# A three-layer decoder block on one core: a new order of work where linear attention hands over to cross attention

## The edit

The order of the work around the hand-over is new; what is computed is the same.

- In the linear closing PE also turns batch 1's context and projects its K, ahead of the last output product; ACT copies its halves; DVE also makes K's slots of batch 0 and copies batch 1's tables ahead of the last residual sum. `round_identity` moves there too.
- Step -1 is replaced by written-out heads for PE, ACT and DVE. PE's turns of batch 0 use three PSUM places (`ps_t`, `ps_s`, `ps_o`) in place of one, V of batch 0 comes between them, K of batch 2 is projected in the head and no more in step 0. The engines no longer wait for the last residual sum at their start; PE waits for it ahead of the second turn of Q, POOL ahead of its constants.
- POOL rotates K of batch 1 before the second inverse root and before the constants; the later inverse roots stand behind the step of their number.
- The statistics of batches 4 to 15 are no longer two runs of six between the steps: `row_statistics` puts three, two, one, three and three of them at five places of steps 0 and 1. The output weight's low half moves from the end of step -1 into step 0. ACT loads the table of exponentials once, before the first step.

```
         high_o(TOTAL - 1, 1)
+        attention.ctx_high(act, 1, 1)
         attention.copy_q(act, 0)
+        attention.copy_k(act, 1)
...
         turn_o(TOTAL - 1, 1)
+        attention.turn_ctx(pe, 1, 1)
         project_o(TOTAL - 2, 0, wo[1])
         attention.project_q(pe, 0, range(4))
+        attention.project_k(pe, 1, 1)
         project_o(TOTAL - 1, 1, wo[1])
...
+        attention.ctx_low(dve, 1, 1)
         attention.normalise(dve, 1)
+        attention.round_identity(dve)
+        dve.wait_ge(attention.slots_set, 6)
+        attention.fill_slots(dve, "k", 0, 0)
         attention.rotate_first_q(dve)
+        attention.copy_tables(dve, 1)
         add_y(TOTAL - 1, NB - 1)
...
         if project:
             self.turn_x(pe, l)
+        if project and not (isinstance(s, int) and s == 0):
             self.project_k(pe, l, p)
...
     def vector_step(self, dve, s, p):
...
+        if first:
+            self.row_statistics(dve, 4, 7)
         if attend:
             self.maxima(dve, s, 3)
             self.split_max(dve, s)
+        if second:
+            self.row_statistics(dve, 9, 10)
+            self.variances(dve, 2)
+            self.row_statistics(dve, 10, 13)
...
+        if second:
+            self.row_statistics(dve, 13, 16)
+            self.variances(dve, 3)
         if project:
             self.copy_tables(dve, l)
+        if first:
+            self.output_weight_low(dve)
...
             invert(0)
             self.rotate(pool, "k", 0)
+            self.rotate(pool, "k", 1)
+            invert(1)
+            self.rotate(pool, "q", 1)
             pool.wait_ge(self.linear_y_added, linear_over)
...
+    def tensor_head(self, pe):
+        pe.wait_ge(self.slots_set, 6)
+        pe.wait_ge(self.ident_made, 1)
+        for j in range(2):
+            self.turn_first(pe, "k", j)
+        self.turn_x(pe, 1)
+        for k in range(self.CT):
+            self.project_v(pe, 0, 0, k, True)
+        for j in range(2, 4):
+            self.turn_first(pe, "k", j)
+        self.turn_first(pe, "q", 0)
+        pe.wait_ge(self.linear_y_added, done(self.linear_steps - 1))
+        self.turn_first(pe, "q", 1)
+        self.project_q(pe, 1, range(4))
+        for j in range(2, 4):
+            self.turn_first(pe, "q", j)
+        self.logits(pe, 0, 0, 0)
+        self.turn_ctx(pe, 2, 0)
+        self.logits(pe, 0, 0, 1)
+        self.project_k(pe, 2, 0)
+        self.logits(pe, 0, 0, 2)
...
+    def scalar_head(self, act):
...
+        self.copy_q(act, 1)
+        for j in range(2, 4):
+            self.copy_q_cols(act, 0, 0, j)
+        self.ctx_high(act, 2, 0)
...
+    def vector_head(self, dve):
+        self.fill_slots(dve, "q", 0, 0)
+        self.x_low(dve, 1)
+        self.variances(dve, 1)
+        self.fill_slots(dve, "k", 1, 1)
+        self.maxima(dve, 0, 0)
+        self.normalise(dve, 2)
+        self.ctx_low(dve, 2, 0)
+        self.maxima(dve, 0, 1)
+        self.fill_slots(dve, "q", 1, 1)
+        self.maxima(dve, 0, 2)
```

More of the change, by code:

```diff
@@ L688, in __init__ @@
         self.inv_sum = sb("inv_sum", [P, H // 2, 1], F32)
+        self.table_touch = sb("table_touch", [P, 1], F32)
         self.attn = sb("attn", [P, H, HD], F32)
@@ L938, in tensor_step @@
         l, m, n, o = s + 2, s + 1, s - 1, 1 - p
-        if isinstance(s, int) and s == -1:
-            self.turn_ctx(pe, l, p)
         if attend:
@@ L1076, in attn_high, with load_exponential @@
                        ACT.Copy).then_inc(self.attn_hi, 1)
+    def load_exponential(self, act):
+        act.activation(self.table_touch[:, :], self.ones[:, :], ACT.Exp)
     def output_weight_high(self, act):
@@ L1096, in scalar_step @@
         l, m, n, o = s + 2, s + 1, s - 1, 1 - p
-        if isinstance(s, int) and s == -1:
-            self.ctx_high(act, l, p)
         if finish:
@@ L1146, in normalise @@
         row = self.x[:, at, :].rearrange("p b d -> p (b d)")
-        early = isinstance(m, int) and m < 4
+        early = isinstance(m, int) and m < 5
         dve.wait_ge(self.rstd_done, 1 + m // 2 if early else 4)
@@ L1249, in vector_step @@
         project, turn, attend, finish = self.stages(s)
+        first, second = [isinstance(s, int) and s == i for i in range(2)]
         over = not isinstance(s, int) or s >= 2
@@ L1253, in vector_step @@
             self.add_output(dve, n - 1)
-        if project:
+        if project and not first:
             self.ctx_low(dve, l, p)
+        if first:
+            self.row_statistics(dve, 4, 7)
         if attend:
@@ L1272, in vector_step @@
                 self.normalise(dve, l + 1)
+            if first:
+                self.row_statistics(dve, 7, 9)
             self.fill_slots(dve, "k", l, p)
@@ L1337, in run @@
         NB, H, HD = self.NB, self.H, self.HD
-        FIRST, LOOPS = range(-1, 2), (NB - 6) // 2
+        FIRST, LOOPS = range(0, 2), (NB - 6) // 2
         LAST = range(2 + 2 * LOOPS, NB - 2)
@@ L1406, in _ @@
                 pool.memset(self.values[i][:, :, HD + 1:32], 0.0).then_inc(self.const_set, 1)
-            for l in range(1, 4):
+            for l in range(2):
+                self.add_bias(pool, l)
+            for l in range(2, 4):
+                self.pool_step(pool, l)
                 invert(l)
-                self.pool_step(pool, l)
             with pool.Fori(2, NB // 2) as i:
@@ L1466, in _, with turn_first @@
             self.tensor_tail(pe, self.after)
+    def turn_first(self, pe, which, j):
+        if which == "k":
+            turned, copied, bank = self.k_turned, self.k_cols_done, self.first_bank(which, j)
+            pe.wait_ge(self.k_lo, done(0))
+        else:
+            turned, copied, bank = self.q_turned, self.q_cols_done, self.first_bank(which, j)
+            pe.wait_ge(self.q_lo, done(0))
+        if j >= 2:
+            pe.wait_ge(copied, done(j - 2))
+        self.turn_slots(pe, self.slots[which][0], j, bank).then_inc(turned, 1)
@@ new lines, in first_bank @@
+    def first_bank(self, which, j):
+        if which == "k":
+            return self.ps_t[:, 4 * (j % 2):4 * (j % 2) + 4, :].rearrange("p i t -> p (i t)")
+        return self.ps_o[:, :, :].rearrange("p i t -> p (i t)") if j % 2 else self.ps_s[:, :]
+    def tensor_head(self, pe):
[19 more added lines that the diff above has]
+        self.logits(pe, 0, 0, 2)
@@ new lines, in scalar_head @@
+    def scalar_head(self, act):
+        for j in range(2):
+            self.copy_k_cols(act, 0, 0, j)
+        self.x_high(act, 1)
+        self.copy_v(act, 0, 0)
+        for j in range(2, 4):
+            self.copy_k_cols(act, 0, 0, j)
+        for j in range(2):
+            self.copy_q_cols(act, 0, 0, j)
+        self.copy_q(act, 1)
+        for j in range(2, 4):
+            self.copy_q_cols(act, 0, 0, j)
+        self.ctx_high(act, 2, 0)
[10 more added lines that the diff above has]
+        self.maxima(dve, 0, 2)
@@ L1685, in start_tensor, with row_statistics @@
               self.attn_turned, self.out_done, self.o_turned)
+    def row_statistics(self, dve, first, last):
+        for b in range(first, last):
+            dve.bn_stats(self.stats[:, b, :], self.x[:, b, :]).then_inc(self.stats_done, 1)
     def variances(self, dve, i):
         first, last = self.BATCHES[i:i + 2]
-        for b in range(first, last):
-            dve.bn_stats(self.stats[:, b, :], self.x[:, b, :]).then_inc(self.stats_done, 1)
+        if i < 2:
+            self.row_statistics(dve, first, last)
         dve.wait_ge(self.stats_done, last)
```

32 lines of the change are left out of this document (12 added, 20 removed).

## What the kernel has to compute

```
x = x + linear_attention(layernorm(x))                 # 32 heads of 64: relu q, k; (k^T v); q kv / q sum(k); @ Wo + bo
x = x + cross_attention(layernorm(x), ctx, positions)  # 32 heads of 16, below
x = x + ffn(layernorm(x))                              # FP4 weights, silu(gate) * up, down, RMS norm

cross_attention:  q = rope(h @ Wq, pos)   k, v = split(ctx @ Wkv)   k = rope(k, pos)
                  w = softmax(q k^T / 4)  out = (w v) @ Wout + bout
```

## The kernel as it stood

| what | value |
|---|---|
| median of three runs | 1566.43 us |
| the profiled execution | 1567.11 us, of which the span is 1565.2 us |
| PE busy | 1514.0 us (97%) |
| DVE, ACT, POOL busy | 827.3, 571.6, 511.3 us (53, 37, 33%) |
| bytes moved | 34.00 MB, mean 22 GB/s |

### One profiled run, no edit

The page is one execution under the profiler, slowest core; times in us unless marked ns, Lnnn a source line. Parts: engine busy times, 40 slices in busy tenths (PEclk is TensorE's granted clock), DMA queues, the critical chain, the costliest instruction groups (busy, mean ns, idle before and its releaser), DMA issues.

```text
span 1565.2 us, 25722 instructions
## 1 busy us (share of the span) xinstructions
PE 1514.0 (97%) x9310; PEld 1243.3 (79%) x9310; DVE 827.3 (53%) x1782; ACT 571.6 (37%) x1095; POOL 511.3 (33%) x367
## 2 busy tenths in 40 slices
PE   6999999999999999999999879999999989999998
PEld 5888888888888888888888657777777667888886
DVE  4643343333333333333333676666666798676767
ACT  4331222221211121121222245656565656444443
POOL 2431204004004021040040354444344858364643
PEclk9999999999999999999999979999999999999999
DMA  5110100101001001001000100000000000000001
GB/s 168 55 54 1 55 1 2 54 0 55 1 2 55 1 1 54 2 13 49 1 1 1 41 8 7 9 8 8 8 5 8 14 11 4 1 1 28 9 19 55
DMA packets 35327, 34.00 MB, mean 22 GB/s; under 512 B 12163, under 2 KB 27538, under 8 KB 35222
## 3 DMA queue, kind: packets, MB, share of 16 engines
q1 hardware_dynamic: 35222, 32.60, 6.5%
HBM read 27.87 MB, written 4.19 MB: 20 GB/s over the span
## 4 chain that ended last, share of the span: by engine, by line
PE 92%; DVE 4%; issue 2%; DMA 1%; ACT 1%; SPq 0%; POOL 0%; DVEq 0%; ACTq 0%; POOLq 0%
PE c_ps_g L2055 9%; PE a_kv_ps L50 8%; PE a_kv_ps L52 8%; PE a_kv_ps L51 8%; PE c_ps_y L2071 7%; PE a_q_ps L50 4%; PE a_q_ps L52 4%; PE a_q_ps L51 4%; PE a_last_ps L50 4%; PE a_last_ps L52 4%; PE a_last_ps L51 4%; PE a_kvm_ps L404 4%; PE a_num_ps L413 4%; PE b_ps_s L851 3%; PE b_ps_x L50 2%; PE b_ps_t L888 2%
## 5 line engine op out<-in xcount | busy, mean ns | idle before, releaser
L534 DVE COPY a_kv_diag<-a_kvm_ps 64x130 f32<-64x130 f32 x256 | 74.3, 290 | 480.7 <-PE a_kvm_ps L404 478.9
L2148 DVE SCALAR_TENSOR_TENSOR c_acc<-c_ps_g,c_gu_s,c_acc 128x512 f32<-128x512 f32 x264 | 191.6, 748 | 65.1 <-ACT c_acc L2122 34.3
L313 ACT ACTIVATE a_k_rows<-a_kv_ps 128x256 f32<-128x256 f32 x128 | 49.1, 384 | 401.2 <-PE a_kv_ps L52 401.2
L276 POOL TENSOR_TENSOR a_odd<-raw,ones 128x1024 fp32r<-128x1024 f32 (+1 forms) x12 | 29.3, 2477 | 271.0 <-PE a_last_ps L52 271.0
L557 DVE TENSOR_TENSOR x<-x,a_last_ps 128x512 f32<-128x512 f32 x128 | 87.9, 687 | 32.9 <-PE a_last_ps L52 32.5
L50 PE MATMUL a_kv_ps<-even,a_h_colsh 128*128 128x512 f32 x256 | 103.3, 403 | 0.0
L328 ACT ACTIVATE a_q_cols<-a_q_ps 128x512 f32<-128x512 f32 x64 | 38.2, 598 | 178.2 <-PE a_q_ps L52 178.2
L52 PE MATMUL a_kv_ps<-even,a_h_colsl 128*128 128x512 f32 x256 | 101.9, 398 | 0.0
L51 PE MATMUL a_kv_ps<-even,a_h_colsh 128*128 128x512 f32 x256 | 101.5, 397 | 0.0
L2055 PE MATMUL c_ps_g<-even,c_w_gu 128*128 128x512 f32 x288 | 92.7, 405 | 9.1 <-DVE c_acc L2148 2.9
L50 PE MATMUL a_kv_ps<-a_odd,a_h_colsh 128*128 128x512 f32 x256 | 100.1, 391 | 0.0
(11 more groups left out here) (392 smaller groups left out, 3980.3 us busy)
## 6 DMA issues: line engine op xcount, KB each, us to landing
raw<-in_L_attn_Wk SPq DMA_DIRECT2D x8, 512.0 KB, 4.8
raw<-in_L_attn_Wv SPq DMA_DIRECT2D x8, 512.0 KB, 6.2
raw<-in_L_attn_Wq SPq DMA_DIRECT2D x8, 512.0 KB, 3.7
raw<-in_L_attn_Wo SPq DMA_DIRECT2D x8, 512.0 KB, 6.7
x<-in_x SPq DMA_DIRECT2D x3, 1024.0 KB, 11.1
out_x<-x SPq DMA_DIRECT2D x3, 1024.0 KB, 4.2
normed<-in_ctx SPq DMA_DIRECT2D x16, 128.0 KB, 2.1
raw<-in_L_xattn_Wq SPq DMA_DIRECT2D x1, 1024.0 KB, 5.5
```

The costliest lines, as they stand in the source:

```text
L534: ins = dve.tensor_copy(kv_diag[p][at, :, AUG * e:AUG * (e + 1)], kvm_ps[at, 0:PAIRS * 2 * AUG].rearrange("p (j e) -> p j e", j=PAIRS) [:, ...
L2148: dve.scalar_tensor_tensor(acc, self.psum("group", n, q), self.gu_s[:, a, n % self.C, k:k + 1], acc, ALU.mult, ALU.add).then_inc(self.summ ...
```

## Forecast, written ahead of the run

PE was full nearly everywhere except at the hand-over from linear to cross attention. Gains of 13.0, 11.5 and 8.5 us at the three marks gave 1558.6 us profiled, 1558.0 by the median; range 1552.5 to 1563.0.

## Timing with the edit

Run time went down by 0.59%.

The changed kernel takes 1556.24 us (median of six runs, 1555.24 to 1560.31) where the kernel before took 1566.20 beside it: a ratio of 0.9941, 95% interval 0.9926 to 0.9956, about 10 us less. The forecast was 1558.0. The profiled execution takes 1555.24 us (span 1553.4) against 1567.11 (span 1565.2), 11.8 us less in the span.

What follows compares the result with a forecast made beforehand.

Steps and rivals of the forecast that it cites:

- The head: Linear closing to batch 0's first logits: done at 895.95 us, including a 1.05 us wait for Q's slots.
- two large waits: PE at the hand-over: 5.5 us for batch 2's context low half, 2.4 us for the last residual sum.
- rival C: ACT waits for the output weight's transfer; a landing in 17 us would leave 1566, no change; chance 0.05.
- To the first mark: First logits to PE's turn of batch 0's maxima: DVE is the path, 10.5 us; mark 13.0 us earlier.
- rival B: PE's half clock comes one to two stretches more, 3.1 us each: 1561.0 to 1564.1 us; chance 0.18.
- Step 0: First mark to PE's turn of batch 1's maxima: 23.9 us before 22.37, scaled heads about 1.0 late; 11.5 earlier.
- wait of 2.95 us: Step 0: PE idles for the third chunk's maxima, K's slots of batch 2 being late; a net 2.0 more.
- Step 1: Second mark to PE's turn of batch 2's maxima: 23.8 us before 20.87, tables behind statistics, PE waiting 2.95.
- The sum: At the third mark, PE's turn of batch 2's maxima: 8.5 us earlier, PE full from there; chance 0.55.
- signs named ahead: Right: first mark some 13 us earlier, waits about 3 us; wrong: step 0 under 21 us, long windows at 0.50.
- A: DVE and POOL don't hold each other up where it counts: 13.7 us less, 1552.7; chance 0.17.
- D: PE's clock stays at 0.50 through both steps: 21 us worse than forecast, 1579; chance 0.05.

Runs made afterwards that it cites:

- kernel 4: The changed kernel plus 21 idle products on PE in its waits in the head and step 0; 1556.80 us, ratio 0.9931.
- kernel 5: Kernel 3 plus twelve idle products on PE in the head's waits for row maxima; 1552.62 us, ratio 0.9908.
- kernel 7: Kernel 5 with the output weight's low half on DVE moved in step 0 behind batch 1's second maxima; 1551.24 us, ratio 0.9904.
- kernel 9: Kernel 7 plus three idle products on PE in each of step 0's waits for Q's and K's columns; 1551.78 us, ratio 0.9902.
- kernel 10: Kernel 9 with the statistics of batches 10 to 12 moved later in step 1, to where DVE waits; 1549.58 us, ratio 0.9890.
- kernel 2: The kernel before with only the statistics spread over steps 0 and 1 as in the changed kernel; 1566.68 us, ratio 1.0003.
- kernel 3: The changed kernel with batch 3's tables ahead of the last three statistics, which go to the end of step 1; 1555.02 us, ratio 0.9926.
- kernel 6: Kernel 2 with batch 3's tables ahead of the last three statistics; 1562.14 us, ratio 0.9976.

## Afterwards

### Why the prediction was right

**The head.** The seam's two large waits are gone, as forecast. The wait for Q's slots was 0.90 us (888.54), forecast 1.05; the first logits were done 17.54 us behind the turn of x (892.85 and 0.66), forecast 18.24 (895.95 less 877.71). The last residual sum came 0.37 us later against that turn (884.70 and 886.07 us), forecast 0.6; half of the forecast's figure is a slip, since the terms it names, 882.72 and 3.6 us, add up to some 886.35 and not to 886.65. ACT's weight (894.20, 1.90 us) and its load of the table (896.12, 1.28 us) lay in its idle time, with no wait for the transfer: rival C did not come.

**To the first mark** the forecast had 10.5 us with DVE as the path; it took 12.73. This is the term that was wrong, in its size and in who sets it. The clock fell to 0.50 from 896.60 to 910.10 us, DVE waited for PE ahead of the maxima at 899.79 (0.91 us), and PE's products at half clock became most of the path. Kernels 4, 5, 7, 9 and 10 put a price on it: with idle products in the head's waits the clock stays at 1.00 and the stretch from the turn of x to the first mark is 27.97 to 28.00 us, 2.3 less than in the changed kernel and near the 28.74 of the forecast (18.24 and 10.5). The forecast's sum priced the clock in step 0 alone; only its bounds and rival B allowed for more.

**Step 0**, forecast 23.9, took 21.34. The weight's low half held the rotation up as forecast (2.94 us at 905.66), but neither the wait of 2.95 us nor that of 1.0 came, because PE itself was slow in the head: Q's copy, its work, came too late for a meeting, and the slots had time. Both waits are there where the clock is kept up: 1.57 and 1.05 us in kernel 4, 1.77 for the heads in kernel 9. So the chain was right in kind for a PE at full clock, its first wait about twice too large, and the half clock, left out one term earlier, hid it. The two errors, 2.2 us too little to the first mark and 2.6 us too much in step 0, nearly cancel by the second mark (11.5 forecast, 12.45 measured). That is luck, and not the mechanism.

**Step 1**, forecast 23.8 with a wait of 2.95, took 22.90 with one of 1.83. The chain is the one foretold, instruction by instruction: tables behind the statistics at 929.23 (1.65 us behind the mark; 2.2 forecast), the rotation late, the slots meeting Q's rotation at 933.65, the scaled heads late at 937.85. Kernels 2, 3 and 6 show it in both directions. The Trainium skill (SBUF — State Buffer, "Who interferes with whom") says that whoever issues first has the shared pair of ports for the whole instruction; the rows agree, with 0.70, then POOL's 1.79, then 1.66. For the statistics the forecast named rows beside which POOL was idle (907.22 to 912.17); a row that bears on it is in the changed kernel, two of them in 1.28 us at 910.05 beside POOL's operation of 1.35 us at 909.92.

**The sum** was 8.5 us at the third mark and came to 10.4, which the medians' 10.0 fit; the 1.74 us ahead of the seam belong to one execution. Of the signs named ahead, the first mark (11.4 us earlier in place of 13) and step 1's wait behind late tables came, with PE full behind the third mark. In step 0 neither the wait of 3 us nor K's slots of over 2.5 us came, and two signs of being wrong came or nearly did: a long window at 0.50, and a step 0 of 21.34 us with slots at 1.4.

**The rivals.** A (no holding up) is refuted by the rows at 933.65 and 934.38, and for step 0 by kernel 4; where no meeting came, the late copy of Q was the reason. B (more half clock) was right about the head and wrong about the whole: 13.5 and 3.5 us at half clock, where before it was 6.5, 10.3 and 6.5, the first and the last in the earlier trace rows and the middle one, which the forecast left out when it said that both were over in 6.5 us, from 908.30 to 918.60 (clock 0.50). D's long stay came nowhere: the longest stretch is 13.5 us. The Trainium skill (TensorE: Matmul & The Clock Gate, "HAM oscillation — how this bites in real kernels") tells of a loop in which each pass starts at the low clock again, behind a wait for a transfer of some 3 to 5 us. The rows show falls behind shorter waits, for DVE and ACT, of 0.3 to 1.9 us (kernels 2, 4, 7, 9 and 10), and the same short waits without a fall (kernels 2 and 7, last section); in kernels 4, 5, 7, 9 and 10 the fall in the head is gone where its waits are filled.

### What to carry to other kernels

At a hand-over count from a mark ahead of it and give each step its own stretch: a gain in one step and a loss in the next look like no change at all (kernel 2), and one instruction out of place, here a copy of 0.17 us behind three statistics, can take nearly all of it. When PE leaves its half clock, the waits that it hid come out; expect the next engine's lateness before the gain, and move that work too (kernels 4, 9 and 10). Work in which DVE reads two tensors from SBUF belongs beside instructions of POOL that nobody waits for (kernel 7).
